# A fused gated attention and mixture-of-experts block: another order for the prologue and the last pair, and weights spread over the steps

**Trace summary.** How to read it: one execution, slowest core, us unless ns; L and a number is a source line. 1 busy time by engine, 2 the same in 40 slices (tenths; PEclk the granted TensorE clock), 3 DMA queues, 4 the chain that set the end, 5 groups by cost and what they waited for, 6 DMA issues and landing times.

```text
span 538.1 us, 11641 instructions
## 1 busy us (share of the span) xinstructions
PE 484.0 (90%) x3602; PEld 321.9 (60%) x3603; DVE 316.7 (59%) x761; ACT 183.1 (34%) x370; POOL 244.2 (45%) x304
## 2 busy tenths in 40 slices
PE   3969799989898998969679999999999999999980
PEld 1536667676766676847346666666666666666640
DVE  2468787888888787875634444444444444444440
ACT  2595554646464656631511111111111111111110
POOL 1030315252516161652325656655566565556651
PEclk9998999999999899989889999999999999999995
DMA  8991357797888767788643455544444554544452
GB/s 265 413 400 58 121 164 172 161 184 154 188 129 228 155 163 159 171 107 69 189 138 62 79 81 87 88 84 91 78 78 78 84 85 84 96 79 78 78 80 37
DMA packets 39995, 71.19 MB, mean 132 GB/s; under 512 B 11104, under 2 KB 11360, under 8 KB 39456
## 3 DMA queue, kind: packets, MB, share of 16 engines
q1 hardware_dynamic: 30048, 49.82, 38.0%
q0 software_dynamic: 9920, 21.01, 22.4%
HBM read 47.31 MB, written 23.50 MB: 132 GB/s over the span
## 4 chain that ended last, share of the span: by engine, by line
DMA 43%; DVE 23%; issue 10%; ACT 6%; SPq 5%; PE 5%; POOL 4%; POOLq 1%; DVEq 0%; ACTq 0%
DMA out<-rows,add_rows 25%; DMA stage<-wsrc 6%; DMA meta<-meta_d 5%; DVE rows L1150 4%; DVE wr L819 4%; SPq L355 3%; DMA out<-rows 3%; POOL meta_d L456 2%; DMA x_d<-wr 2%; SPq L356 2%; DVE stats_x L935 2%; DVE act_h L827 1%; ACT wr L576 1%; DVE wr L914 1%; DVE wr L907 1%
## 5 line engine op out<-in xcount | busy, mean ns | idle before, releaser
L530 POOL DMA_INDIRECT out<-rows,add_rows x39 | 62.3, 1598 | 67.9 <-DVE rows L1150 56.1
L1389 PE MATMUL d_ps<-wr,stage 128*128 x351 | 82.1, 379 | 1.0 <-DVE stage L870 1.0
L1372 PE MATMUL u_ps<-wr,slots_t 128*128 x468 | 82.6, 313 | 0.0
L1372 PE MATMUL g_ps<-wr,slots_t 128*128 x468 | 77.7, 317 | 1.9 <-DVE slots_t L1131 1.0
L1250 PE MATMUL u_ps<-ring,ws 128*128 128x256 f16 x480 | 61.8, 288 | 15.7 <-DVE act_h L844 15.7
L1150 DVE TENSOR_SCALAR rows<-d_ps,meta,ffn_gate 128x512 f32<-128x512 f32 x39 | 31.6, 810 | 61.8 <-DMA out<-rows,add_rows 56.7
L1372 PEld LDWEIGHTS g_ps<-wr,slots_t 128*128 128x128 f16 x468 | 46.2, 99 | 32.1 <-issue 3.8
L1250 PEld LDWEIGHTS u_ps<-ring,ws 128*128 128x128 f16 x480 | 48.7, 103 | 24.6 <-DVE act_h L844 13.8
L870 DVE COPY stage<-sim_ps 128x768 f16<-128x768 f16 x39 | 21.8, 558 | 60.4 <-PE sim_ps L1380 60.4
L819 DVE SCALAR_TENSOR_TENSOR wr<-stage,wr 128x544 f16<-128x544 f32 x64 | 46.6, 743 | 18.0 <-ACT wr L633 17.7
L495 POOL DMA_INDIRECT ring<-hid_d,gather_rows x41 | 41.5, 1013 | 33.4 <-POOL gather_rows L491 32.1
(11 more groups left out here) (190 smaller groups left out, 719.1 us busy)
## 6 DMA issues: line engine op xcount, KB each, us to landing
stage<-wsrc SPq DMA_DIRECT2D x64, 272.0 KB, 6.0
wr<-ssrc SPq DMA_DIRECT2D x4, 1088.0 KB, 14.0
wr<-xT SPq DMA_DIRECT2D x4, 1024.0 KB, 15.6
wr<-x SPq DMA_DIRECT2D x8, 512.0 KB, 7.9
x_d<-wr SPq DMA_DIRECT2D x16, 256.0 KB, 4.7
rows<-x_d SPq DMA_DIRECT2D x16, 256.0 KB, 4.4
out<-rows SPq DMA_DIRECT2D x16, 256.0 KB, 5.1
hid_d<-wr SPq DMA_DIRECT2D x9, 256.0 KB, 10.5
```

The lines of the kernel that those rows point to most:

```text
L530: pool.indirect_dma_start(out=out, out_offset=bass.IndirectOffsetOnAxis(add_rows[:, 1 - r:2 - r], 0), in_=rows[:, 1 - r, :], in_offset=Non ...
L1372: mm = pe.matmul(ps[:, 0:F], xs[:, a, c, :], w[:, b, at + c * F:at + (c + 1) * F], start=(c == 0 and i == 0), stop=(c == HC - 1 and i == 2))
L1389: mm = pe.matmul(d_ps[:, p, :], act_t[:, p, a, c, :], w[:, b, DOWN + c * H:DOWN + (c + 1) * H], start=(c == 0 and i == 0), stop=(c == FC - ...
```

**Old kernel.**

| | before |
|---|---|
| median of 3 runs | 540.18 us (539.24 to 541.9) |
| the profiled execution: its own time | 540.11 us |
| its span in the profile | 538.1 us |
| TensorE matmul busy | 484.0 us, 90% |
| VectorE busy | 316.7 us, 59% |
| ScalarE busy | 183.1 us, 34% |
| GpSimd busy | 244.2 us, 45% |

**Computes.**

```python
def reference(x, ctx_512, ...):
    # attention-like block
    p = layernorm(x)
    kv = ctx_512 @ W_k.T + b_k
    out = einsum('bij,bjd->bid', p, kv)
    sim = einsum('bid,bjd->bij', out, kv) * 512 ** -0.5
    sim = (sim - mean(sim)) * rsqrt(var(sim) + 1e-6) * ln_gamma + ln_beta
    x = x + tanh(g_xattn[0]) * softmax(sim)
    # mixture of experts
    h = layernorm(x)
    scores = softmax(h @ gate_weight.T)
    topk_w, topk_idx = top_k(scores, 2)           # then made to sum to 1
    g = silu(einsum('th,efh->tef', h, w_gate)) * einsum('th,efh->tef', h, w_up)
    y = einsum('te,teh->th', cw, einsum('tef,ehf->teh', g, w_down))
    y = y + (silu(h @ sw_gate.T) * (h @ sw_up.T)) @ sw_down.T
    return x + tanh(g_ffn[0]) * y
```

**Change tried.** The calls of several engines are put in another order. In the prologue the store of the first x1 tiles goes ahead of the first four weight chunks and of the clearing of three tables; ScalarE's `norm(0)` ahead of `square_sims(1)`; the low halves of pair 0's tokens are made on VectorE (`first_tokens_low`) and no longer on GpSimd. In each step VectorE does the second third's `third_gate` and `third_hidden` ahead of `route_choose`, and TensorE does `sims` ahead of the last `third_up`. `STEP_CHUNKS` gives steps 1 to 3 eight chunks each and the last pair twelve; the last two steps leave their last chunk's low half to the code behind them. In the last pair all engines have another order; TensorE's `router_ranks` comes behind the first `third_up` and `pair_down`. The whole diff:

```diff
--- before.py
+++ after.py
@@ -20,7 +20,7 @@
 CHUNK = UNIT // EIGHTHS
 EXPERT_CHUNKS = E * EIGHTHS
 STAGES = 4
-STEP_CHUNKS = (4, 7, 7, 7, 8, 8, 8, 15)
+STEP_CHUNKS = (4, 8, 8, 8, 8, 8, 8, 12)
 STEP_FIRST = tuple(sum(STEP_CHUNKS[:m]) for m in range(NPAIR))
 
 PAIR = 2 * P
@@ -290,15 +290,6 @@
                     sp.wait_ge(eighth_low, i - STAGES + 1)
                 sp.dma_start(stage[:, i % STAGES, :], wsrc[i]).then_inc(eighth_loaded[i % STAGES], 16)
 
-            for i in range(STAGES):
-                load_eighth(i)
-
-            sp.wait_ge(fill_ready, 1)
-            sp.dma_start(meta_d.rearrange("(p c) k -> p (c k)", p=P),
-                         fill.rearrange("p c k -> p (c k)")).then_inc(cleared, 16)
-            sp.dma_start(hid_d[T:T + P, :], zero.bitcast(fp16)).then_inc(cleared, 16)
-            sp.dma_start(out[T:T + P, :], zero).then_inc(cleared, 16)
-
             def store_x1(n):
 
                 for t in range(2):
@@ -357,26 +348,32 @@
                   .then_inc(meta_loaded[r], 16)
 
             store_x1(0)
+            for i in range(STAGES):
+                load_eighth(i)
             store_tokens(0)
             load_x(2)
+
+            sp.wait_ge(fill_ready, 1)
+            sp.dma_start(meta_d.rearrange("(p c) k -> p (c k)", p=P),
+                         fill.rearrange("p c k -> p (c k)")).then_inc(cleared, 16)
+            sp.dma_start(hid_d[T:T + P, :], zero.bitcast(fp16)).then_inc(cleared, 16)
+            sp.dma_start(out[T:T + P, :], zero).then_inc(cleared, 16)
             for m in range(NPAIR - 1):
                 step(m)
             i = STEP_FIRST[NPAIR - 1] + STAGES
             load_x1(NPAIR - 2, 0)
             load_x1(NPAIR - 2, 1)
-            for u in range(4):
+            for u in range(3):
                 load_eighth(i + u)
             store_out(NPAIR - 2, 0)
-            load_eighth(i + 4)
             store_out(NPAIR - 2, 1)
-            load_eighth(i + 5)
+            for u in range(i + 3, EXPERT_CHUNKS):
+                load_eighth(u)
 
             sp.wait_ge(tables_ready, 1)
             sp.wait_ge(slots_scattered, 64 * NPAIR)
             load_meta(0, 0)
             load_meta(1, 1)
-            for u in range(i + 6, EXPERT_CHUNKS):
-                load_eighth(u)
             load_x1(NPAIR - 1, 0)
             load_x1(NPAIR - 1, 1)
             store_out(NPAIR - 1, 0)
@@ -477,7 +474,6 @@
 
             root_sims(0)
             root_x1(0)
-            tokens_low_half(0)
             root_sims(1)
             for m in range(NPAIR - 1):
                 step(m)
@@ -499,9 +495,10 @@
             third_low_half(NPAIR - 2, 2)
             scatter(NPAIR - 2, 0)
             scatter(NPAIR - 2, 1)
+            third_low_half(NPAIR - 1, 0)
             scatter(NPAIR - 1, 0)
             scatter(NPAIR - 1, 1)
-            for k in range(THIRDS):
+            for k in range(1, THIRDS):
                 third_low_half(NPAIR - 1, k)
 
             pool.wait_ge(tokens_stored[0], 16 * NPAIR)
@@ -717,8 +714,8 @@
             prep_xkv(1)
             for c in range(2, 5):
                 shared_high(c)
+            norm(0)
             square_sims(1)
-            norm(0)
             prep_xkv(2)
             prep_kv(3)
             tokens_out(0, 0)
@@ -730,23 +727,22 @@
             for m in range(NPAIR - 1):
                 step(m)
             m, i = NPAIR - 1, STEP_FIRST[NPAIR - 1]
+            third_tanh(m, 0)
+            exp_router(m)
             split_eighth(i)
-            exp_router(m)
-            third_tanh(m, 0)
-            for u in range(1, 5):
-                split_eighth(i + u)
+            split_eighth(i + 1)
             third_high(m, 0)
-            for u in range(5, 8):
-                split_eighth(i + u)
+            split_eighth(i + 2)
+            split_eighth(i + 3)
+            split_eighth(i + 4)
             third_tanh(m, 1)
-            split_eighth(i + 8)
+            split_eighth(i + 5)
             third_high(m, 1)
-            split_eighth(i + 9)
+            split_eighth(i + 6)
             third_tanh(m, 2)
-            split_eighth(i + 10)
-            split_eighth(i + 11)
+            split_eighth(i + 7)
             third_high(m, 2)
-            for u in range(i + 12, EXPERT_CHUNKS):
+            for u in range(i + 8, EXPERT_CHUNKS):
                 split_eighth(u)
 
             act.wait_ge(pad_cleared, 2)
@@ -944,6 +940,12 @@
                 dve.wait_ge(x1_root, n + 1)
                 dve.scalar_tensor_tensor(x1_shift[:, :], moments_x1[:, :, 0], -1.0, x1_r[:, :], ALU.mult, ALU.mult)\
                    .then_inc(shift_ready, 1)
+
+            def first_tokens_low(t):
+
+                dve.wait_ge(tokens_high, t + 1)
+                dve.tensor_tensor(halves[t][:, 1, :], x_in[:, 0, t, :], halves[t][:, 0, :], ALU.subtract)\
+                   .then_inc(tokens_low, 1)
 
             def route_choose(m):
 
@@ -1048,15 +1050,15 @@
                 weight_low(i + max(c - 4, 1))
                 if m:
                     shared_out(m - 1, 1)
+                third_gate(m, 1)
                 if q < NPAIR:
                     attention_logits(q)
+                third_hidden(m, 1)
                 route_choose(m)
-                third_gate(m, 1)
                 for u in range(max(c - 3, 2), c - 2):
                     weight_low(i + u)
                 if q < NPAIR:
                     attention_top(q)
-                third_hidden(m, 1)
                 if m == 0:
                     shared_low(6)
                 if m == NPAIR - 2:
@@ -1066,7 +1068,8 @@
                 third_hidden(m, 2)
                 if m == 0:
                     shared_low(7)
-                weight_low(i + c - 1)
+                if m < NPAIR - 2:
+                    weight_low(i + c - 1)
 
             dve.memset(ws[HALF:P, 1, SHARED - H:SHARED], 0.0).then_inc(pad_cleared, 1)
             center(0)
@@ -1084,8 +1087,10 @@
             shared_low(1)
             attention_norm(0)
             attention_x_stats(1)
+            first_tokens_low(0)
+            router_weights()
+            first_tokens_low(1)
             attention_scale(1)
-            router_weights()
             shared_low(2)
             attention_logits(1)
             attention_top(1)
@@ -1096,32 +1101,30 @@
 
             m, i = NPAIR - 1, STEP_FIRST[NPAIR - 1]
             route_choose(m)
+            half_low_half(m - 1)
+            third_gate(m, 0)
+            weight_low(i - 1)
             weight_low(i)
-            route_place(m)
-            third_gate(m, 0)
-            half_low_half(m - 1)
             third_hidden(m, 0)
             weight_low(i + 1)
+            weight_low(i + 2)
+            shared_out(m - 1, 0)
+            route_place(m)
             slot_tables()
-            weight_low(i + 2)
+            third_gate(m, 1)
+            shared_out(m - 1, 1)
+            third_hidden(m, 1)
             weight_low(i + 3)
-            shared_out(m - 1, 0)
             weight_low(i + 4)
-            shared_out(m - 1, 1)
+            third_gate(m, 2)
             weight_low(i + 5)
-            third_gate(m, 1)
+            third_hidden(m, 2)
             weight_low(i + 6)
-            third_hidden(m, 1)
-            weight_low(i + 7)
-            third_gate(m, 2)
-            weight_low(i + 8)
-            third_hidden(m, 2)
-            weight_low(i + 9)
             half_low_half(m)
-            for u in range(10, 14):
-                weight_low(i + u)
+            for u in range(i + 7, EXPERT_CHUNKS - 1):
+                weight_low(u)
             shared_out(m, 0)
-            weight_low(i + 14)
+            weight_low(EXPERT_CHUNKS - 1)
             dve.wait_ge(eighth_low, EXPERT_CHUNKS)
             dve.memset(act_hl[:, :, :, F:FP], 0.0).then_inc(pad_cleared, 1)
 
@@ -1329,9 +1332,9 @@
                 turn_tokens(m + 1, 1)
                 if m == NPAIR - 2:
                     router_ranks(m)
-                third_up(m, 2)
                 if m + 3 < NPAIR:
                     sims(m + 3)
+                third_up(m, 2)
                 if m < NPAIR - 2:
                     router_ranks(m)
 
@@ -1341,8 +1344,8 @@
             prep_kv(0)
             prep_keys(0)
             first_columns()
+            sims(0)
             prep_kv(1)
-            sims(0)
             prep_xkv(0)
             prep_kv(2)
             prep_keys(1)
@@ -1397,9 +1400,9 @@
             m = NPAIR - 1
             router_logits(m)
             third_gate(m, 0)
-            router_ranks(m)
             third_up(m, 0)
             pair_down(m - 1, 0)
+            router_ranks(m)
             pair_down(m - 1, 1)
             for k in range(1, THIRDS):
                 third_gate(m, k)
```

**Predicted.** The prediction took TensorE's few waits up to the slot loop to set the time, the loop staying at about 265 us. From 540 us, less 11 (steps), 2 (prologue) and 4 (last pair), plus 3 (new waits): 526 us, between 516 and 536.

**Effect.** Run time went down by 0.63%.

| | before | changed |
|---|---|---|
| median of 20 runs | 541.87 us (539.24 to 543.19) | 538.39 us (535.94 to 539.89) |
| the profiled execution: its own time | 540.11 us | 538.73 us |
| its span in the profile | 538.1 us | 536.9 us |

The ratio is 0.9937, with a 95% interval of 0.9922 to 0.9952: 3.5 us faster, and outside the range of 516 to 536 us. (Ahead of the prediction it says that the last two steps leave a chunk's low half to the code behind them; only the last one does.)

The account below looks back on a forecast made before the run.

Parts of the forecast that it names:

- 3 us taken off for new waits: Whole kernel: a rest of 3 us added back to the time for what new waits give back.
- TensorE's few waits set the time: Up to the slot loop: TensorE is nearly always busy, so its waits, the largest 15.7 us in seven, set the time.
- Each of these waits costs another 1.3 us: Steps: matmuls behind TensorE's wait for the second third's product run at about 232 ns, not 122; 8 us in six steps.
- The term of the steps, 11 us: Six steps: product some 4 us earlier frees up to 12 + 8 = 20 us of TensorE, of which 11 are counted.
- VectorE becomes the next bound: Steps: VectorE, busy 80 to 90%, gets three more chunks of 0.74 us; one reason to count 11 of 20 us.
- The prologue, 2 us: Prologue: low halves on VectorE and norm before the squares cut most of a 2.9 us wait, gaining 2 us.
- The last pair, 4 us of gain: Last pair: no 4.6 us hold by router_ranks, part of a 3.8 us wait gone, less late metadata; 4 us gained.
- the metadata loaded behind the last chunk: Last pair: slot metadata loads behind the last weight chunk, so the first gather may make TensorE wait some 2 us.
- The removal of the 4.6 us wait for the counts: Last pair: router_ranks no longer holds TensorE for 4.6 us; part of the 4 us gain.
- Transfers as the rival, 543 us: Steps: transfers set the pace, ScalarE's 34.1 us of chunk waits grows, savings are eaten; slower by over 0.5% given 0.05.
- late metadata for 3 us: Last part of the transfers rival: the late slot metadata adds 3 us.

**Why the prediction was wrong.**

It forecast 526 us, from a sum of 11 us out of the steps, 2 us out of the prologue, 4 us out of the last pair and 3 us taken off for new waits. Measured were 538.39 us against 541.87.

**"TensorE's few waits set the time" is the step that failed.** The steps are paced by VectorE and its short round trips to ScalarE and GpSimd. In the kernel before this is read from the trace: in three steps VectorE's waits, 12.6 us in all, are all on such round trips, while TensorE waits about 2 us in each step for VectorE's product of the second third. In the changed kernel it is shown by two reliefs of about the same size. With VectorE's layer-norm statistics over 64 of 512 columns it took 527.85 us, 9.6 us less by the ratios to the kernel before (0.976 and 0.9937), and each step 25.5 us instead of 27.1. With ten of TensorE's matmuls (2.2 us) left out for each pair it took 538.28 us (0.9946), and each step kept its 27.1 us. Nor does TensorE's lower clock make the pace: with the last pair's old order put back, four steps had their matmuls at full clock behind the wait and still took 26.8 to 27.0 us. The change took the wait away and TensorE got another in its stead, 5.4 us in six waits for the ranks that VectorE computes.

The share of busy time invites this mistake. The Trainium skill ("Perfetto Trace Analysis", section Identifying the Most-Contended Engine) takes the engine with the highest occupancy as the most contended, but judges TensorE by its share of peak arithmetic and its weight loads' busy share, because matmul busy time doesn't tell how close it is to its peak. In a step of the kernel before matmuls were busy 93%, weight loads 68% and VectorE 82%: by the weight loads' share VectorE comes first, and the trace agrees. Matmul busy time also grew without more work, from 2.78 to 4.45 us for the same 24 matmuls at the lower clock.

**"Each of these waits costs another 1.3 us", 8 us in six steps, was read from one wait and doesn't hold for most.** The kernel before:

```profile
65.12 2.70 PE L1250 MATMUL u_ps<-ring,ws 128*128 128x256 f16 x12 [2.97 <-DVE act_h L844]
...
147.07 1.49 PE L1250 MATMUL u_ps<-ring,ws 128*128 128x256 f16 x12 [1.93 <-DVE act_h L844]
...
202.93 1.48 PE L1250 MATMUL u_ps<-ring,ws 128*128 128x256 f16 x12 [1.35 <-DVE act_h L844]
```

Only the waits of 2.97 and 2.80 us had slower matmuls behind them; the other four, of 0.90 to 1.93 us, had none. That is 2.5 us, not 8.

**The term of the steps, 11 us, was too large as well.** The earlier product was real, 4.5 us earlier in the fifth step. The order inside the steps, put alone into the kernel before, brought 4.7 us (536.41 against 541.09). Had TensorE's wait been slack and nothing else changed, it should have brought next to nothing; but the order moved VectorE's own work as well, and VectorE's waits in three steps fell from 12.6 to 5.8 us. Not all of that gain lies in the steps: in the profiled executions 2.3 us of 4.4 do, and 1.6 us come in the slot loop, whose first matmuls ran at full clock. And the steps hadn't 11 us to give: with VectorE relieved a step takes 25.5 us, of which TensorE is busy 25.25, and five of the six steps, from pair 1 to pair 6, 135.1 us before, could so lose 7.6 us at most.

**"VectorE becomes the next bound" was said, and priced too low.** It was the bound already. Three more chunks of 0.74 us, as read, come on top, and one cost that wasn't foreseen: behind the earlier product GpSimd's subtraction now runs beside route_choose, where two small instructions that took 0.26 us together took 1.88 us in every other step of the changed kernel. With the order alone they did so in each of three steps, 4.9 us of the 5.8 us by which VectorE's busy time grew, and these steps were together only 0.9 us shorter. The Trainium skill ("GPSIMD Engine Reference", section 1, Specifications) says that GpSimd shares its memory interfaces with VectorE and contends with VectorE instructions that have two inputs there or run in a 2-port mode. The two slowed ones have two inputs, so the trace agrees. A cast with one input was slowed too, in the kernel before at 135.27 us (1.02 us, in the changed kernel 0.17); in which mode it ran no trace shows.

**The prologue, 2 us, came out as a later start.** The first shared product moved from 38.88 to 40.01 us. The wait for GpSimd's low halves was cut from 2.9 to 1.5 us, but ScalarE, with the squares now behind the norm, copied the tokens out 1.3 us later. The prediction had left this copy, the last link before the first shared product, out of its chain. What the first step won back (1.25 us ahead at pair 1) has not been tested apart.

**The last pair, 4 us of gain, was a loss of 4.3 us.** With the last pair's old order put back on all engines the changed kernel took 533.78 us (ratio 0.9857 against 0.9937). The prediction named one cause, the metadata loaded behind the last chunk, and its size, some 2 us, but as a deduction from a gain. It was what ended last: with SyncE's order alone put back the kernel took 535.50 us (0.9892), 2.4 us less than the changed one. The gain it was deducted from didn't come. In the changed kernel time won by TensorE was slack: made to end the last pair 8.5 us sooner by two moves on ScalarE, it only waited 9.15 us for the first gather, and the kernel took 538.96 us. The removal of the 4.6 us wait for the counts wasn't tested alone; with the old order it was back (3.7 us) in the faster kernel. What makes up the rest of the 4.3 us stays open.

**Transfers as the rival, 543 us:** not what happened in the steps. From 82 to 162 us ScalarE's waits for chunks were 8.3 us before and 7.7 us after, although three more chunks stood in the steps. Its last part, late metadata for 3 us, did come true, with 2.4 us.

The main cause, then: the order inside the steps gained 4.7 us, where 11 us were forecast, because VectorE and not TensorE paced the steps, and the new last pair took 4.3 us back, 2.4 us of them by SyncE's late metadata loads. The prologue and the chunks' spread have only a joint figure: between the steps' order alone (536.41 us) and everything but the last pair (533.78 us) lie 2.6 us.

**What to carry to other kernels.**

A wait on the busiest engine isn't proof that it sets the pace: look whether the engine it waits for ever waits for it in return, directly or by way of a third; VectorE had no wait on TensorE in three steps of the trace before, only round trips to ScalarE and GpSimd. Then relieve each of the two by the same small amount and see which one shortens the step. Removing a wait from an engine that follows moves the wait to the next point where the two meet. Where two chains join at a stage's end, here the last products and the first gather, find for each the last command that starts it, and try the small control loads ahead of the bulk loads in the queue that issues both in order: here this was worth 2.4 us.

**What the runs showed of the hardware.**

- Two VectorE instructions of 16 columns with two inputs took 1.88 us together, against 0.26 us, where GpSimd's 128 x 512 subtraction of 1.17 us ran; they ended 0.13 us after it.
- In the changed kernel 24 matmuls took 4.45 us instead of 2.78 us behind a TensorE wait of 1.49 us in two steps, and 2.78 us behind waits of 0.2 us and one of 1.68 us. So the length of the wait alone doesn't decide. With the last pair's old order put back, three waits of 1.49 us and one of 1.67 us had 2.78 us behind them, and only one more of 1.49 us had 4.45 us. The granted clock was 1.00 in the former steps and 0.93 in the latter, a mean of the two levels of 1.2 and 2.4 GHz.
- The slot loop's first twelve matmuls took 3.44, 3.59 and 3.70 us where TensorE had waited 1.2 us (the kernel before), 2.0 and 9.15 us for the gather, and 1.96 us where it had waited 0.4 us, but also in the kernel with VectorE relieved, where it had waited 1.3 us. The granted clock was 0.53 in the 3.59 us and 1.00 in the 1.96 us behind the 0.4 us wait.
